# Sink attention: the next batch's rows normalised by GpSimd and turned in step 8, the third block's projection put behind the last products with v

**Profiler page.** How to read it: one execution, slowest core, us unless ns; L and a number is a source line. 1 busy time by engine, 2 the same in 40 slices (tenths; PEclk the granted TensorE clock), 3 DMA queues, 4 the chain that set the end, 5 groups by cost and what they waited for, 6 DMA issues and landing times. The chain is left out here.

```text
span 1654.9 us, 30995 instructions
## 1 busy us (share of the span) xinstructions
PE 1199.2 (72%) x9043; PEld 818.8 (49%) x9044; DVE 1078.9 (65%) x3914; ACT 783.1 (47%) x2297; POOL 663.5 (40%) x746
## 2 busy tenths in 40 slices
PE   2799999982688707878797775798999972778500
PEld 1475757562366503646464543575767661456300
DVE  4778787867655437786868645777787858455322
ACT  0555555552544305857576631656464642444200
POOL 0714141400377457474734002523223200677475
PEclk9798989995699958989898987899989985799755
DMA  3500000000134711010100000000000000244622
GB/s 106 195 2 1 2 1 2 2 2 26 33 96 100 76 27 26 14 27 14 26 14 14 1 0 1 1 2 2 2 1 1 2 27 0 64 99 93 60 53 65
DMA packets 59901, 52.91 MB, mean 32 GB/s; under 512 B 13427, under 2 KB 51957, under 8 KB 59765
## 3 DMA queue, kind: packets, MB, share of 16 engines
q0 software_dynamic: 10240, 20.99, 8.0%
q1 hardware_dynamic: 47588, 29.16, 6.0%
q10 hardware_dynamic: 1936, 1.07, 0.2%
HBM read 33.36 MB, written 15.73 MB: 30 GB/s over the span
## 5 line engine op out<-in xcount | busy, mean ns | idle before, releaser
L650 ACT ACTIVATE f_probs<-f_probs,f_neg_max 128x256 f32<-128x256 f32 (+1 forms) x512 | 238.8, 470 | 7.2 <-DVE f_neg_max L518 7.2
L1134 POOL DMA_INDIRECT f_tile_rows<-rows,f_tile_tokens x192 | 184.1, 959 | 51.6 <-issue 50.5
L518 DVE CUSTOM_DVE_ANT_0 f_probs<-bank,const_bf 128x256 f32<-128x256 f32 (+1 forms) x512 | 174.2, 386 | 40.2 <-PE bank L777 37.6
L794 PE MATMUL bank<-const,f_probs 128*128 128x128 f32 x896 | 162.9, 301 | 32.7 <-ACT f_probs L650 29.3
L614 POOL COPY f_spread<-f_scale 128x1024 f32<-128x1024 f32 x32 | 33.4, 1042 | 373.3 <-DVE f_scale L550 373.3
L528 DVE COPY f_probs_T<-bank 128x512 f32<-128x512 f32 (+1 forms) x192 | 119.2, 621 | 45.0 <-PE bank L813 41.3
L1218 DVE COPY f_tile_actT<-bank 128x128 f32<-128x128 f32 x192 | 56.0, 292 | 137.6 <-PE bank L1182 135.6
L794 PEld LDWEIGHTS bank<-const,f_probs 128*128 128x128 f32 x896 | 102.2, 149 | 74.6 <-ACT f_probs L650 48.7
L1177 PE MATMUL bank<-w_up,f_tile_rowsT 128*128 x384 | 134.7, 434 | 0.1
L813 PE MATMUL bank<-f_probs_T,f_v 128*64 128x128 f32 x1792 | 129.4, 287 | 0.0
L1202 ACT ACTIVATE f_tile_rowsT<-bank,col 128x128 f32<-128x128 f32 x192 | 70.6, 368 | 121.3 <-PE bank L1170 119.2
(11 more groups left out here) (286 smaller groups left out, 3006.4 us busy)
## 6 DMA issues: line engine op xcount, KB each, us to landing
expert_rows<-f_tile_y SPq DMA_DIRECT2D x192, 64.0 KB
w_up<-in_L_ffn_W_up SPq DMA_DIRECT2D x2, 2048.0 KB, 12.4
f_tile_rows<-rows,f_tile_tokens POOLq DMA_INDIRECT x192, 2.8
rows<-f_rms_rows SPq DMA_DIRECT2D x8, 256.0 KB, 2.6
l_own_a<-l_dup SPq DMA_DIRECT2D x16, 128.0 KB, 2.4
l_fetched_rows<-expert_rows,l_slots POOLq DMA_INDIRECT x64, 2.5
f_c_rows<-expert_rows,route_slot POOLq DMA_INDIRECT x64, 2.5
out_dram<-x SPq DMA_DIRECT2D x1, 1024.0 KB, 5.1
```

Of the source, the lines that this page charges most:

```text
L518: last = dve.tensor_tensor_reduce(out=probs[:, n % 4, h, 0:w], in0=scores[n % 4][:, h * w:(h + 1) * w], in1=mask, scale=-1.0, scalar=3.0e3 ...
L650: last = act.activation(probs[:, n % 4, h, 0:w], probs[:, n % 4, h, 0:w], ACT.Exp, scale=-1.0, bias=neg[:, blk, col:col + 1], accum_out=su ...
L794: last = pe.transpose(turned[n % 2][:, at:at + P], probs[:, n % 4, h, j * P:(j + 1) * P], ident)
L1134: pool.indirect_dma_start(out=rows[:, j, :], out_offset=None, in_=g.rows_dram, in_offset=bass.IndirectOffsetOnAxis(ap=idx[:, j:j + 1], axi ...
```

**Timings so far.**

| | before |
|---|---|
| median time | 1654.72 us |
| the profiled execution's own time | 1656.69 us |
| its span in the profile | 1654.9 us |
| TensorE busy | 1199.2 us, 72% |
| TensorE weight loads busy | 818.8 us, 49% |
| VectorE busy | 1078.9 us, 65% |
| ScalarE busy | 783.1 us, 47% |
| GpSimd busy | 663.5 us, 40% |
| mean granted TensorE clock | 0.854 |

**Computes.**

```python
# x: (4, 512, 128); H, KV, DH = 16, 4, 64; WINDOW = 128
h = _rmsnorm(x, attn_norm_w)          # x is the layer norm of the input
qkv = h @ qkv_w + qkv_b
q = qkv[..., :H * DH].reshape(Bx, Tx, H, DH).transpose(0, 2, 1, 3)
k = qkv[..., H * DH:H * DH + KV * DH].reshape(Bx, Tx, KV, DH).transpose(0, 2, 1, 3)
v = qkv[..., H * DH + KV * DH:].reshape(Bx, Tx, KV, DH).transpose(0, 2, 1, 3)
q = _apply_rope(q, sin, cos)
k = _apply_rope(k, sin, cos)
logits = jnp.einsum('bhqd,bhkd->bhqk', q, k) / math.sqrt(DH)   # k, v repeated for 4 heads
mask = (j > i) | (i - j > WINDOW)
logits = jnp.where(mask, -jnp.inf, logits)
lse = jax.nn.logsumexp(logits, axis=-1, keepdims=True)
denom_log = jnp.logaddexp(lse, attn_sink.reshape(1, H, 1, 1))
attn = jnp.exp(logits - denom_log)
y = jnp.einsum('bhqk,bhkd->bhqd', attn, v)
x = x + (y @ proj_w + proj_b)
```

**Change tried.** VectorE no longer normalises the next batch's rows. GpSimd does, with the same two operations, behind its rope work of the batch before. TensorE turns those rows in step 8 and not 4, ScalarE scales them in step 9 and not 5. Two waits are added, since the bank `misc` is now used later: the turning waits for the last addition of the batch before, and the first turning of scales waits for the scaled rows. The third block's projection goes from step 31 to behind the last product with v, and its addition on VectorE from the last step of `pairs` to behind the second rope chunk (k == 1) of the next batch, or behind `pairs` for the last batch.

```diff
-        NEXT_NORM, NEXT_TURN = 1, 4
+        NEXT_TURN = 8
...
                         if tail is not None:
+                            if k == 1:
+                                add_proj(tail, EARLY - 1)
                             for j in TURNS.get(k, ()):
                                 scale_y(tail, j)
...
-                        if n > 2 * PAIRS and n % PAIRS == 1 and n // PAIRS - 2 < EARLY:
+                        if n > 2 * PAIRS and n % PAIRS == 1 and n // PAIRS - 2 < EARLY - 1:
                             add_proj(b, n // PAIRS - 2)
...
-                        if n == NEXT_NORM and not last:
-                            rows_norm(b + 1)
...
                 pairs(NB - 1, True)
+                add_proj(NB - 1, EARLY - 1)
                 for j in range(2 * EARLY, NH):
                     scale_y(NB - 1, j)
...
+                def rows_norm(b):
+                    pool.wait_ge(hT_turned, b)
+                    blks = slice(b * BPS, (b + 1) * BPS)
+                    pool.tensor_tensor(hn[:, :, :], g.x[:, blks, :],
+                                       g.stat.mean[:, blks].unsqueeze(2).broadcast_to([P, BPS, D]), ALU.subtract).then_inc(centred, 1)
+                    pool.wait_ge(centred, b + 1)
+                    pool.tensor_tensor(hn[:, :, :], hn[:, :, :],
+                                       g.stat.rr[:, blks].unsqueeze(2).broadcast_to([P, BPS, D]), ALU.mult).then_inc(normed, 1)
+
                 rotate(0)
+                rows_norm(1)
                 residual(pool, g, c.row("proj_b"), u_made)
                 for b in range(NB - 1):
+                    if b:
+                        rows_norm(b + 1)
                     spread_scales(b)
                     rotate(b + 1)
...
                     if b:
                         pe.wait_ge(hT_ready, b)
+                    if b > 1:
+                        pe.wait_ge(added, (b - 1) * (EARLY + 1))
                     for j in range(BPS):
                         last = pe.transpose(misc[:, j * P:(j + 1) * P], hn[:, j, :], ident)
...
                     if j:
                         pe.wait_ge(yT_ready, b * NH + j)
+                    elif b + 1 < NB:
+                        pe.wait_ge(hT_ready, b + 2)
...
                         if n == NP + 1:
                             mix(NM - 1)
+                            project(b, EARLY - 1)
...
-                            if j == 4:
+                            if j == 4 and n // PAIRS < EARLY:
                                 project(b, n // PAIRS - 1)
```

**After the run.** New time over old: 1.0018, so close to no change.

The changed kernel took 1660.32 us (median of 20 runs, 1657.82 to 1662.66). The kernel before, in 20 runs with which these are compared, took 1657.34 us. The ratio is 1.0018, 95% interval 1.0012 to 1.0025: slower by about 3 us (2 to 4 us), where 7 us less had been forecast. The profiled execution has a span of 1659.2 us, before 1654.9. Of the 12.8 us between the forecast time and the measured one 2.6 lie in the starting point: the forecast started from 1654.72 us, the median of three runs.

What follows compares the result with a forecast made beforehand. Bound by a three-engine chain in a batch's first steps, then TensorE from about step 9; 1.7 us gained less 0.56 paid back, six times, about 7 us, gave 1647.5 us, range 1641 to 1654 (8 in 10).

Steps and rivals of the forecast that it cites:

- What bounds the stretches: First steps of a batch: no engine full, a chain over VectorE, ScalarE and TensorE; from about step 9 TensorE bounds.
- The gain of 1.7 us where rows were normalised and turned: At each change of batch: fifth step's turning starts 0.6 us earlier, missing turning of rows saves about 1.1 us.
- 0.6 us for the normalisation: Thin first steps of a batch: without VectorE's normalisation the fifth step's turning starts 0.6 us earlier.
- 1.1 for the missing turning: Thin first steps of a batch: TensorE no longer turns the rows there, about 1.1 us gained.
- Six times: All changes of batch: net gain of 1.1 to 1.2 us at each of six, about 7 us.
- GpSimd has time before step 8: GpSimd's queue: its two normalisation operations fit before step 8; no cost in us given.
- way to the other side: GpSimd's normalisation slows VectorE, full stretch about 2 us a batch longer: about 1660 us; slower by over 0.3%: chance 0.09.
- The payback of 0.56 us: Full stretch of each batch: the same turning costs TensorE an estimated 0.56 us, at twice the clock.
- The projection, 0 to 0.3 us won a batch: Rope stage: next rope starts about 1.9 us earlier, but TensorE sets its end, so 0 to 0.3 us gained a batch.

**Why the prediction was wrong.**

The forecast was 1647.5 us, from a gain of 1.7 us at each of six changes of batch, less 0.56 us paid back at each, and next to nothing from the projection. The kernel became 3 us slower. (In what follows, "the first scales" are the softmax scales of a batch's first block of 128 rows, ready in step 9; turning is TensorE's transposition; a tail is what follows the last scales of a half.)

**Main cause.** The change wins 7.7 us in the thin stretch ahead of the first scales, in only four of the six changes of batch, and gives back more. In the traces:

- 5.1 us behind the first scales of the same four, because ScalarE, in program order, now stands in step 9 for the turned rows (0.82 us), and TensorE then stands for ScalarE's exponentials (0.56 us). With only the turning and scaling moved (VectorE still normalising) this stretch took 5.4 us more; with GpSimd normalising and the turning in step 5 it was back at its old length, and the kernel took 0.9998 (0.9989 to 1.0007) of the time before, where with step 8 it took 1.0017 (1.0008 to 1.0026). These two kernels, both without the moved projection, differ in nothing but that place: it is the one part whose removal is seen to take a loss away in the timed runs.
- 3.4 us in the first batch of each half, where the new GpSimd work pushes back long operations that hold VectorE: 2.2 us by the hold itself, 1.2 us behind it, where TensorE's clock stays at 0.50 for longer. With these long operations moved out of the way the loss of batch 0 fell to 0.8 us; the timed difference fell only from 3.0 to 2.2 us, which the noise could also give.
- 2.0 us through the moved projection, in rope stages and tails. Alone it took 1.0014 (1.0004 to 1.0024) of the time before; taken back out of the change it left the time as it was (1.0017 for 1.0018). That it adds to the timed 3 us is not shown.

Another 1.3 us in the last batches is the moment at which TensorE's clock rises (0.6 us in the first half, where it rises 1.2 us later against the same rows, and 0.7 in the second, 1.6 us later).

**What bounds the stretches.** Right. The first steps of a batch are thin (TensorE 12.59 of 16 us busy) and held by a chain over three engines: from 142 to 158 us of the kernel before VectorE waited up to 2.4 us for TensorE's scores, ScalarE 1.16 us for VectorE and TensorE up to 0.83 us for ScalarE's exponentials. From about step 9 TensorE is full (59.62 of 60 us busy).

**The gain of 1.7 us where rows were normalised and turned.** Right in size where it came, 7.7 us in four changes, 1.9 each, but partly by luck. The forecast was a sum, 0.6 us for the normalisation and 1.1 for the missing turning. With the turning alone moved 2.7 us were won in four, 0.67 each and not 1.1; with GpSimd's normalisation and a turning in step 5 3.4, 0.85 each and not 0.6; with both 7.9, 0.45 a time more than the two together. In one such change of batch TensorE's granted clock is at 1.00 from 153 us on, where in the kernel before it was at 0.50 until 155; so part of the gain is likely the clock's; how much is not shown.

**"Six times".** This step failed. Batch 0 of each half differs: GpSimd makes the residual there, 12 us in three operations, beside the first pairs. The profile before showed it: an operation of VectorE on 16 columns that takes 0.17 us elsewhere took 4.52 us, from just behind the start of GpSimd's last residual operation (68.86) to its end (73.4). In the changed kernel that end comes at 74.1 us, though VectorE had arrived 0.86 us sooner, and the batch needs 23.43 us from its last rope chunk to its first scales and not 22.34. What releases VectorE there is the end of GpSimd's queue, and the change put two operations in front of it. The prediction asked only whether GpSimd has time before step 8, which it has, and not what stands behind in its queue and whom that holds. The prediction's way to the other side, about 1660 us, named GpSimd's normalisation crossing VectorE and a full stretch longer by about 2 us a batch. The first was the right kind of cause at the wrong place: beside the two new operations of 1.04 us VectorE's rows kept their length (0.29 us for 128x128 and 0.42 for 128x256 of `bank`, as in the kernel before with GpSimd idle), and the old ones behind them hold it. The second came, 1.27 us a time and not 2. That the time landed there is in part luck, as 5 of the 12 us that it counted were paid.

**The payback of 0.56 us.** This step failed: mis-sized, it measured 1.27 us on average (5.06 in four). The forecast counted only TensorE's own time for the turning. But ScalarE's scaling has a fixed place in its program, so it waits 0.82 us for the turning and then works 0.6 us, and the exponentials behind it reach TensorE late; TensorE waits 0.56 us for them. With GpSimd normalising and the turning in step 5 the stretch behind took 13.97 us and not 15.46. In four changes that place cost 4.5 us of the gain ahead of the first scales and saved 5.9 behind: turning in the thin stretch was the cheaper of the two, though ScalarE's wait for it had been longer there, 2.11 us.

**The projection, 0 to 0.3 us won a batch.** This step failed in sign. VectorE's first rope chunk did start 1.86 us earlier relative to the last scales, and all of it went into a longer wait for TensorE (3.34 us in place of 1.48), as the prediction's own sentence that TensorE makes the chunks without a pause says. What it missed are two small costs: 0.18 us in each rope stage, in an addition that overlaps GpSimd's work (0.98 us in place of 0.78), and 0.47 us in each tail, where the last batch has no rope stage to hide the projection in and the next turning waits for it.

**How far the traces carry.** The sums come from one profiled execution of each kernel, and two terms move with the clock by up to 2.8 us between kernels (batch 3, the tails). The four costs and the gain add up to 4.1 us, the trace shows 4.35 us in the attentions and the timed runs 3. The timed ratios have intervals of about 0.001 either way, 1.6 us. Two things are repeated in every trace with the part in question and in none without it: about 1.3 us a time behind the first scales with the late turning (not in batch 0, where the clock is low), and the 2.2 us of hold in the first batches with GpSimd's normalisation, while its residual follows. How the timed 3 us split between turning, hold and projection is not settled.

**What to carry to other kernels.**

Before work is moved to an engine that seems free, look at what stands behind it in that engine's queue and whom its end releases; a tiny operation that takes many times its usual time (here 4.52 us beside 0.17) marks such a place, and it has to be looked for in each batch, as the first one can differ. Moving work out of a thin stretch into a full one can cost more than its busy time if another engine, in its fixed order, must stand to pass the result on: here 1.27 us a time for 0.66 us of turning. A hold also leaves TensorE idle, and here its clock stood at 0.50 until 2.1 to 4.4 us behind the first scales that followed. And an earlier start of an engine (1.86 us) was worth nothing here while its next wait was for the one that makes the chunks.

**What the runs showed of the hardware.**

- VectorE's operation on 128x16, begun 0.03 us behind the start of a GpSimd operation on 128x2048, took 4.52 us (kernel before, `f_den<-f_neg_max,row`, 68.89 us), and one begun 0.52 us behind such a start 4.02 us (1054.18 us); a `tensor_scalar` on `f_den` begun 0.07 us behind it took 4.48 us (kernel after, 69.66 us). Each ended within 0.04 us of the GpSimd operation. Begun 0.01 us ahead of it the same kind took 0.17 us (kernel after, 69.58 us), and with GpSimd idle 0.17 us (kernel before, 156.10 us). VectorE's copy of 128x256 from `bank` took 0.42 us within the residual's second operation (kernel after, 67.69 us) and 0.41 with GpSimd idle (74.75 us).
- Behind such a hold, in the second half, TensorE's granted clock stood at 0.50 until 2.1 us behind the first scales in the kernel before, and until 4.4 us behind them in the three kernels in which GpSimd normalised ahead of its residual; the stretch behind took 15.5 and 16.5 us. In the kernel before with the residual early, and so without a hold, the clock was at 1.00 from 78 to 80 us, right behind the first scales (76.03 us), and the stretch took 14.1 us.
- GpSimd's normalisation, one whole input and one that is the same for 128 columns, took 1.04 us for 128x512 in the kernel after (L620, L623); its addition of two whole inputs of the same size took 1.27 us in the kernel before (L603, mean of 48), its subtraction with a 16-bit result 1.16 (L595, `f_k_low`, mean of 16).
- The moment at which TensorE's clock goes from 0.50 to 1.00 moved by about 1.2 us relative to the same instructions, and with it a stretch of unchanged work by 0.6 us (batch 3 of the first half: 16.28 to 16.86); in the second half by 1.6 us and the stretch by 0.7 (16.13 to 16.85). Where the clock fell to 0.50 in a tail (GpSimd and step 8), the wait for the last projection took 3.51 us in place of 2.14. Two sums of the table, batch 3 and the tails, differ with the clock by up to 2.8 us between kernels, nearly as much as the whole change costs in the timed runs (3 us).
